# Local attention layers: projections ahead of scores on TensorE, squares and value copy ahead of exponentials on ScalarE

## What was changed

In each slot TensorE calls `project_tile` ahead of `scores_of_pair`, and ScalarE has the block of squares and of the copy of v ahead of that of the exponentials. The instructions and their waits are the same.

```diff
--- before.py
+++ after.py
@@ -1211,10 +1211,10 @@
                     v_done = min(g + 1, CELLS)
                     if before is not None:
                         values_of_pair(before, g)
+                    if n is not None:
+                        project_tile(n, g)
                     if pair is not None:
                         scores_of_pair(pair, g)
-                    if n is not None:
-                        project_tile(n, g)
                     if before is not None:
                         turn_values(before)
 
@@ -1298,13 +1298,6 @@
                 nc.scalar.preload_act_table_set("natural_log_exp_and_others")
                 for g in range(SLOTS):
                     i, n, turned, pair, before, tail = slot(g)
-                    if pair is not None:
-
-                        act.wait_ge(S["sT_ps"], pair + 1)
-                        if pair >= 2:
-                            act.wait_ge(S["pv_ps"], pair - 1)
-                        for e in TWO:
-                            act.activation(E[pair % 2][:, e, :], ps[:, S0 + e, :], ACT.Exp, scale=QK_SCALE).then_inc(S["E_sb"], 1)
                     if n is not None:
 
                         u = n // TILES
@@ -1317,6 +1310,13 @@
                         if u >= V_RING:
                             act.wait_ge(S["pv_ps"], CHUNKS * (u - V_RING + 1))
                         act.activation(v[u % V_RING][:, i, :, 0:HD_B], ps[:, V, :].rearrange(heads, d=HD_B), ACT.Copy).then_inc(S["v_sb"], 1)
+                    if pair is not None:
+
+                        act.wait_ge(S["sT_ps"], pair + 1)
+                        if pair >= 2:
+                            act.wait_ge(S["pv_ps"], pair - 1)
+                        for e in TWO:
+                            act.activation(E[pair % 2][:, e, :], ps[:, S0 + e, :], ACT.Exp, scale=QK_SCALE).then_inc(S["E_sb"], 1)
                     if before is not None:
                         u, c = divmod(before, CHUNKS)
                         act.wait_ge(S["ot_ps"], before + 1)
```

## The program it belongs to

```python
h = shift_token(x)
q, k, v = split(h @ wqkv, 3)                  # 8 heads of 64
q = l2norm(q) * qs
k = l2norm(k) * ksc
q, k = rotary_xpos(q, k)                      # q*cos*scale + rotate_half(q)*sin*scale
bq = q.reshape(b, h, w, 64, d) * 8.0          # windows of 64; keys of this window and the one before
sim = einsum('bhwid,bhwjd->bhwij', bq, look_around(k))
attn = softmax(where(mask, -max, sim))
x = x + (attn @ look_around(v)) @ wo
h = layernorm(shift_token(x)) * lg + lb
a, g = split(h @ w1 + b1, 2)
x = x + (a * gelu(g)) @ w2 + b2
```

## The kernel as it stood

| | |
|---|---|
| time, median of 3 runs | 1455.16 us (1453.36 to 1457.03) |
| the profiled execution: time, span | 1457.6 us, 1456.0 us |
| granted TensorE clock, mean | 0.928 |
| TensorE busy | 1202.5 us (83%) |
| VectorE busy | 923.1 us (63%) |
| ScalarE busy | 677.7 us (47%) |
| GpSimd busy | 589.7 us (40%) |
| TensorE busy in the stretch from 700 to 1350 us | 608.90 of 650 us |
| a slot 0: scores begin, projections begin | 1029.37, 1030.86 us |
| copy of v in a slot | 0.60 us |

### Profiler output for the unedited kernel

One profiled execution on the slowest core, in us unless ns is written; L12 is line 12 of the kernel. 1 busy time (PEld: TensorE's weight loads), 2 busy tenths in 40 slices (PEclk: granted clock), 3 DMA queues, 4 the chain that ended last, 5 costly groups with the idle time before them and its releaser, 6 DMA issues. The chain is left out here.

```text
span 1456.0 us, 37893 instructions
## 1 busy us (share of the span) xinstructions
PE 1202.5 (83%) x15917; PEld 644.4 (44%) x15917; DVE 923.1 (63%) x1480; ACT 677.7 (47%) x1054; POOL 589.7 (40%) x659
## 2 busy tenths in 40 slices
PE   4347999999999884477999999999999999999851
PEld 2113333333333331235655566555555565566511
DVE  7688797897866641375666665666566666665216
ACT  3324666656654552133544554455445554554320
POOL 4664537446443202164554345434543354333000
PEclk9677999999999998688999999999999999999985
DMA  1441424336245111311111011101110111101013
GB/s 49 109 100 25 109 52 112 85 65 130 57 83 117 30 26 66 87 46 30 42 49 49 9 42 49 49 15 36 49 49 18 33 49 49 27 17 42 24 66 116
DMA packets 64371, 82.23 MB, mean 56 GB/s; under 512 B 9890, under 2 KB 48076, under 8 KB 63180
## 3 DMA queue, kind: packets, MB, share of 16 engines
q1 hardware_dynamic: 57712, 76.45, 21.2%
q10 hardware_dynamic: 6492, 3.38, 0.8%
HBM read 42.61 MB, written 22.02 MB: 44 GB/s over the span
## 5 line engine op out<-in xcount | busy, mean ns | idle before, releaser
L1512 POOL TENSOR_TENSOR b_W<-b_W,b_rot 128x512 f32<-128x512 f32 x128 | 160.4, 1274 | 339.4 <-DVE b_rot L1439 339.4
L578 DVE TENSOR_REDUCE a_mN<-a_ps 128x2 f32<-128x256 f32 (+3 forms) x256 | 202.4, 818 | 60.8 <-PE a_ps L378 60.4
L698 ACT ACTIVATE a_E<-a_ps 128x768 f32<-128x768 f32 (+1 forms) x192 | 168.8, 879 | 137.8 <-PE a_ps L404 135.2
L1173 PE MATMUL b_ps<-b_w_qkv,b_hT 128*128 128x512 f32 x384 | 191.0, 633 | 7.1 <-DMA b_hT<-xs 5.3
L418 PE MATMUL a_ps<-a_E,a_v 128*36 128x512 f32 (+3 forms) x1024 | 177.1, 446 | 18.7 <-DVE a_Ot L598 10.4
L1438 DVE TENSOR_TENSOR b_W<-b_ps,b_tab 128x512 f32<-128x512 f32 x128 | 87.8, 686 | 159.2 <-ACT b_sq L1315 159.2
L1307 ACT ACTIVATE b_E<-b_ps 128x512 f32<-128x512 f32 x128 | 69.4, 594 | 204.6 <-PE b_ps L1141 204.6
L1475 POOL TENSOR_TENSOR b_W<-b_W,b_rn 128x512 f32<-128x512 f32 x128 | 129.9, 1042 | 2.4
L372 PE MATMUL a_ps<-a_k,a_q 48*64 48x128 bf16 (+3 forms) x1024 | 78.7, 308 | 36.7 <-DVE a_mN L578 18.9
L1173 PEld LDWEIGHTS b_ps<-b_w_qkv,b_hT 128*128 128x128 f32 x384 | 71.5, 202 | 83.4 <-issue 67.4
L1136 PE MATMUL b_ps<-b_QT,b_KT 64*64 64x128 f32 (+1 forms) x2048 | 107.3, 297 | 0.0
(11 more groups left out here) (188 smaller groups left out, 2639.6 us busy)
## 6 DMA issues: line engine op xcount, KB each, us to landing
a_Pq<-kept_probs SPq DMA_DIRECT2D x128, 72.0 KB
b_v_even<-b_v SPq DMA_DIRECT2D x16, 520.0 KB, 5.1
b_v_even<-b_v SPq DMA_DIRECT2D x16, 390.0 KB, 6.0
split_rows<-a_s SPq DMA_DIRECT2D x16, 384.0 KB, 2.6
a_q<-split_rows SPq DMA_DIRECT2D x32, 192.0 KB, 4.6
a_k<-split_rows SPq DMA_DIRECT2D x32, 192.0 KB, 6.0
split_rows<-a_s SPq DMA_DIRECT2D x16, 256.0 KB, 2.1
b_xT<-xs SPq DMA_DIRECT2D x16, 256.0 KB, 2.8
```

Source lines behind the costliest of these rows:

```text
L578: dve.tensor_reduce(mN[G_ % 2][:, i, 2 * pp:2 * pp + 2], ps[:, first:first + 2, off:off + P * i + P], AX_X, ALU.max).then_inc(S["max_sb"], 1)
L698: act.activation(E[g % 2][:, :, CHUNK_OFF[c]:CHUNK_OFF[c] + n], ps[:, S0:S0 + 2, 0:n], ACT.Exp, scale=SCALE_A).then_inc(S["E_sb"], 1)
L1173: pe.matmul(ps[:, bank, :], hT[u % 2][:, P * i:P * i + P], w_qkv[u // BATCH][:, INNER * part:INNER * part + INNER], start=True, stop=True) ...
L1512: pool.tensor_tensor(w, w, r, ALU.add).then_inc(S["add_sb"], 1)
```

## Measured

New time over old: 1.0071, so slower.

The changed kernel takes 1465.08 us (median of 5 runs, 1463.37 to 1469.27) against 1455.08 us of the kernel before (5 runs too): ratio 1.0071, 95% interval 1.0047 to 1.0094. The profiled execution of the changed kernel has a span of 1467.4 us, that of before 1456.0.

A forecast was written before the change was run, and what follows sets the result against it. TensorE was taken to set the pace, busy 608.90 of 650 us, with the change only moving waits. Terms -4 (slot 0), +4 (slot 1) and +8 (slot 2) gave +8 us: 1462 us, range 1453 to 1470.

The forecast's parts named there:

- Slot 2: Maxima of keys and queries begin 0.5 to 0.6 us later behind the late oT, nothing absorbs it: 15 times, 8 us lost.
- Slot 0: Early rotary products end a 0.52 us wait, late oT holds the output projection: 0.25 us saved, 15 times, 4 us.
- Slot 1: Squares of the tail, behind exponentials and oT, end too late for the variance matmul: 0.3 us lost, 14 times, 4 us.
- Slot 3: No gain, since the 2.4 us wait comes ahead of both orders.
- Units: Repeats counted for the terms: 15 for slots 0 and 2, 14 for slot 1.
- The rival, that the order of TensorE's work alone costs the time: Set up for the experiments: TensorE's own order, or the clock, is what costs; no chance given.
- The rival in the prediction itself: oT not delayed enough to hold TensorE, whole rotary wait goes, some 7 us: 1448 us; faster by over 0.3%: 0.10.

## Afterwards

### Why the prediction was right in sum, and where its steps were off

It forecast 1462 us, slower, from three terms; the kernel takes 1465.1 us instead of 1455.1. The main cause of the outcome is the one it named: ScalarE makes the copy of the turned outputs (oT) behind two exponentials that now can't start before the scores end, and TensorE is held by that copy in slots 2 and 0. With oT put ahead of the exponentials in slot 2 alone, the changed kernel took 1459.0 us; with a copy of 0.5 us put ahead of oT in slot 2 of the kernel before, nothing else changed, that kernel went from 1456.2 to 1461.1 us. In a unit at full clock the late oT costs 0.70 us (0.30 in slot 2, 0.40 in slot 0), TensorE's own order 0.5 us in slots 1 to 3, and the early rotary products give 0.66 us back: together the +0.56 us measured. The forecast had no term for TensorE's order and a term for slot 1 that was too large, so it is in part luck that its sum, +8 us, is so near the 7.8 us of the slots.

- **Slot 2, forecast +0.5 to 0.6 us a unit from the late oT.** Measured +0.50 at full clock, but of two parts: 0.30 is the late oT (gone when oT goes first), 0.20 stays with it gone and has arisen before oT matters: the matmul ahead of the maxima (L1226) comes 5.94 us after the slot's first values instead of 5.74. The forecast had oT itself 0.6 us late; counted from the transposes it started 0.39 us later (1.09 us after them instead of 0.70). oT had almost no slack: before the change the maxima began 0.69 us after its start (1007.74 to 1008.43), and where they wait for it they begin 0.64 to 0.67 us after. That nothing absorbs a late start of the maxima was right: 6.85 to 6.87 us from the first maxima to the next slot's values in all of these kernels.
- **Slot 0, forecast -0.25 us.** Measured -0.26, and again two parts, each larger than forecast: the early rotary products save 0.66 us net of TensorE's order, the late oT takes 0.40 back. The profile listed the waits as 0.52 and 0.21 us; start-to-start distances showed the whole.
- **Slot 1, forecast +0.3 us because the squares of the tail end too late for the variance matmul.** The slot grew by 0.18 us, but mostly not by this. The squares ran from 1051.68 to 1052.30, just ahead of the matmul:

```profile
1050.12 0.66 PE L1110 MATMUL b_ps<-b_ident,b_On 128*128 128x128 f32 x4
1050.61 1.02 PE L1223 MATMUL b_ps<-b_h,b_centre 128*128 128x512 f32 x2
1051.47 1.04 PE L1185 MATMUL b_ps<-b_ident,b_W 128*128 128x128 f32 x8
1051.68 0.62 ACT L1330 ACTIVATE b_sq<-b_ps 128x512 f32<-128x512 f32 x1
1052.35 1.13 PE L1251 MATMUL b_ps<-b_sq,b_mean_w 128*128 128x512 f32 x2
```

  The matmul comes 0.88 us after the transposes of q and k ahead of it (L1185), 0.91 before the change, and no wait on the squares is listed. The step failed because it added up durations: queued ScalarE instructions start 0.5 us apart, not 0.6. Of the 0.18 us the slot had lost 0.15 by the matmul behind the transposes of outputs: these come 5.40 us after the first values instead of 5.31, and the next matmul 0.49 us after them instead of 0.43. At most some 0.04 us can be the squares'. They have no slack left: the variance matmul starts 0.67 us after they do, and with ScalarE's half of the change alone, where it did wait for them, 0.69 us. No run put oT first in slot 1, so this split is read from one trace and not shown by an experiment.
- **Slot 3, forecast 0.** It is +0.14 us, and this is TensorE's order again: with ScalarE's half of the change alone, where oT starts 1.65 us after the transposes instead of 0.70, slot 3 kept its 11.37 us. The forecast took a reordering of TensorE's work as free. The timelines of slot 1 show where such time goes. From the first of the scores to what follows them it is 1.49 us in both kernels (1041.28 to 1042.77, 1048.63 to 1050.12). From the first projection to what follows it was 2.68 us before (1042.77 to 1045.45, transposes of outputs) and is 2.78 us after (1045.85 to 1048.63, scores); another 0.06 us lies between the transposes of outputs and the next matmul. The weight loads differ in step. Before, the first weights of the output transposes were loaded at 1045.02, while the projections still ran to 1045.61:

```profile
1045.02 0.14 PEld L1110 LDWEIGHTS b_ps<-b_ident,b_On 128*128 128x128 f32 x1 [0.24 <-issue]
```

  After, the first weights of the scores are loaded at 1048.62, when the projections end, and those of the output transposes at 1050.11, when the scores end:

```profile
1048.62 0.11 PEld L1127 LDWEIGHTS b_ps<-b_mask_q,b_ident_b 64*64 64x64 bf16 x2 [0.76 <-issue]
1050.11 0.42 PEld L1110 LDWEIGHTS b_ps<-b_ident,b_On 128*128 128x128 f32 x4
```

  The Trainium skill, "TensorE: Matmul & The Clock Gate", "Step-by-step: what each phase is for", says that a weight load is pulled ahead of a running matmul when row groups don't conflict or it goes to the background buffer. The early load of the first row agrees. Why the loads at a switch between full-height projections (128 rows) and half-height scores (64 rows) came late, and whether they are what costs the 0.1 to 0.2 us, no run took apart: it is argued, not shown.
- **Units.** 15 were counted, 14 have both parts. Full-clock sum: 14 x 0.56 = 7.8 us, next to the 8 forecast. Such a sum is no close forecast of the time: for the kernel with oT first in slot 2 it gives +3.6 us over the kernel before (measured +2.9), with oT first in slots 0, 2 and 3 -2.0 (+3.6), with the copy added +6.2 (+4.9), with ScalarE's half alone +25.2 (+19.6).
- **Not foreseen: the clock.** The last tail, untouched by the change, took 29.94 us in both profiles of the changed kernel and 25.95 and 26.79 in those of the kernel before, so about 3.6 us in these profiles; its granted clock was 0.77 against 0.93 and 0.87. In the steady stretch the clock cost 21.7 us (14 falls) in one execution of the changed kernel and 15.5 (10 falls) in another, against 18.9 and 18.5 for the kernel before: no difference that could be put down to the kernel. Nor is a long last tail its own: the kernel before with the added copy took 30.3 us for it, the one with ScalarE's half alone 28.6, and the changed kernel with oT first in slot 2, or in slots 0, 2 and 3, 27.7. Why it was long in both profiles of the changed kernel stays open.

The rival, that the order of TensorE's work alone costs the time, falls as the main cause: the copy that was put ahead of oT lengthened slot 2 with that order untouched. It holds for a remainder that isn't small: 0.20 us in slot 2, 0.14 in slot 3 and some 0.15 in slot 1, together 0.5 us a unit beside the 0.70 of the late oT. No run had TensorE's half of the change alone, so this is what is left over and not a measurement of its own. ScalarE's half alone cost 19.6 us (1475.8 us); TensorE's half on top of it brought the time down to 1465.1. The rival in the prediction itself, that oT would come early enough and 1448 us result, needed oT not to hold TensorE. When oT was in fact put first in slots 0, 2 and 3, a unit at full clock came out only 0.14 us shorter than before the change, and the time was 1459.7 us.

### What to carry to other kernels

When work is moved on the engine that sets the pace, look at what each helper engine has queued behind the moved results: here the exponentials were not urgent, the copy behind them was, and it had less than 0.1 us to spare. Compare starts with starts, at equal granted clock; listed waits can understate what a late operand costs TensorE (0.21 us listed, 0.40 us lost in slot 0), and durations overstate what a queue on ScalarE costs (0.60 us against 0.5). A reordering that saves 0.66 us in one slot and loses 0.3 us in another needs the sum over all slots of a unit, since the one wait that it removes is easy to see and the ones that it makes are spread.

### What the runs showed of the hardware

- ScalarE instructions on 128x512 last about 0.60 us each, but start 0.48 to 0.53 us apart when queued (with ScalarE's half of the change alone the copy of v at 1015.34 and the exponentials at 1015.84; in the kernel with the added copy that copy at 1055.19 and oT at 1055.71). The Trainium skill, "TensorE: Matmul & The Clock Gate", "Architectural detail: the array is 16× 32×32, not 1× 128×128", calls ScalarE's queue a strict FIFO; the traces agree, since oT never started ahead of an exponential listed before it though its operand was there (in slot 2 the transposes ended at 1012.20, the oT behind the exponentials began at 1012.63).
- Slots 2 and 3 of the changed kernel, the same instructions in each unit, took 25.41, 26.85 or 28.38 us in one execution, with the granted clock at 1.00, 0.94 and 0.88 of 2.4 GHz. TensorE had stood 2.5 us in each, waiting for the maxima, so the same idle time was followed by no fall to 1.2 GHz, by one, or by one twice as long. The Trainium skill, the same page, "What's actually happening", says that the clock gate looks at activity in windows that run free of the kernel; the varying count between two executions of one kernel (14 and 10 falls) agrees.
